# The opening of a two-layer adaLN transformer kernel: modulation as rows of four batches

## The chip, the core and the metric

The kernel runs on one NeuronCore of a Trainium2 chip. The metric is device time in microseconds (us) from the start to the end of one execution. TensorE multiplies matrices into PSUM, VectorE, ScalarE and GpSimd do elementwise work, SyncE issues transfers (DMA). Each engine works through its own list of instructions in order, and waits on semaphores that other engines and transfers raise.

## The reference, cut to what matters

```python
def modulation(c, wmod):                    # c: 4 x 256, wmod: 256 x 1536
    mod = (silu(c) @ wmod).reshape(4, 6, 1, 256)
    sa, ca, ga, sb, cb, gb = (mod[:, i] for i in range(6))
    ga = (2 * (ga >= 0) - 1) * maximum(abs(ga), 0.25)      # a guarded gate
    gb = (2 * (gb >= 0) - 1) * maximum(abs(gb), 0.25)

# layer 0, x: 4 batches x 512 tokens x 256
h = layernorm(x) * (1 + ca) + sa
x = x + ga * causal_attention_16_heads(h)   # ALiBi; its output projection has a bias bo
h = layernorm(x) * (1 + cb) + sb
x = x + gb * gated_ffn(h)                   # 256 -> 1024 -> 256
# layer 1, with its own c and wmod
h = layernorm(x) * (1 + ca) + sa
x = x + ga * windowed_attention_8_heads(h)
h = layernorm(x) * (1 + cb) + sb
x = x + gb * (shared_ffn(h) + top1_of_8_experts(h))
```

## The kernel before, in words

The four batches (`B`) of 512 tokens are four tiles of 128 partitions each (`NT`). Everything up to the first iteration of the loop over batches is the opening; it prepares batch 0 and the constants. The loop runs `a_core` (attention of a batch, with the projections of the next one inside) and `b_all` (feed-forward) per batch. Layer 1 and the experts follow. The order on every engine is the order in which the code is written.

The opening, in its own terms:

- The layer norm of batch 0 (`ln_stats`, `ln_pool`, `ln_apply`): VectorE takes statistics, GpSimd the power to -1/2, VectorE writes four normalised tiles `xhat`. TensorE transposes them (line 1238), ScalarE scales and shifts them into `hT` with `modT`, the modulation's shift and scale as columns.
- The projections of queries and keys (line 1314, four chunks) and of values (line 1321). Each query or key chunk is split into three bf16 parts: ScalarE rounds (lines 564, 567), VectorE takes the residual (line 868), GpSimd the third part (line 436, semaphore `a_p3`).
- `stack`: SyncE copies these parts into the stacked operands `qst` and `kst`, six copies of 128 KB for each of four chunks (line 323). Chunks 0 and 1 serve heads 0 to 7, chunks 2 and 3 heads 8 to 15. Three more rows of `qst`, from row `BIAS_ROW` on, hold ones, which GpSimd writes (line 425).
- The modulation as rows. `mod_rows(u)` (line 1306) multiplies one batch's vector, copied into 128 equal columns (`sc_bc`, line 847), with 2 x 256 columns of `wmod`, so that every partition gets the row: 12 jobs of four products over two PSUM banks. ScalarE copies shifts and scales into `gates_bc` (lines 611, 612). Gates are guarded by ScalarE (half the absolute value, `gate_size`, line 619) and VectorE (`gate_rows`, lines 857 and 859). VectorE multiplies gate and bias into `gabo` (line 940), GpSimd adds it to x (`residual_bias`, line 443).
- The modulation as columns: `mod_columns` (line 1289), copied to `modT` by VectorE (`mod_out`).
- The row maxima of the scores of heads 0 to 7 in batch 0: `max_units` (lines 1336 and 1338) on TensorE, a reduction per unit on VectorE (line 887), then a transpose (`turn_max`, line 1343), three parts by ScalarE, VectorE and GpSimd (`max_parts`, `max_resid`, `third_max_part`, line 448), and three small copies by SyncE (`max_rows`, line 329) into `qst`. The first scores of the loop (line 1379) wait for these copies (`a_mrow0`).
- The feed-forward weights are split into two parts: ScalarE rounds (line 626), GpSimd subtracts (line 458).

SyncE's list in the opening: the constants and weights of the start, 24 stacking copies, x of batches 1 to 3, three feed-forward weights, one store of 16 KB (16 rows of modulation, fetched back much later for layer 1), the three rows of maxima, small weights, and 23 zero fills of 128 KB (line 350).

## Time and profile before

| what | value |
|---|---|
| time, median of 3 runs | 1156.82 us (1153.54 to 1157.23) |
| the profiled execution, whole | 1156.18 us |
| its span, first to last instruction | 1154.5 us |
| mean granted TensorE clock | 0.952 |
| TensorE matmul busy | 1013.9 us, 88% |
| VectorE, ScalarE, GpSimd busy | 50%, 33%, 16% |
| TensorE's share of the chain that ended last | 73% |

A time of the profile counts from the start of the span. One fp32 product of the code is two matmul records on TensorE, a transpose is one. In the rows, L1238 is line 1238 of the kernel before, PE is TensorE, DVE VectorE, ACT ScalarE, POOL GpSimd, and SPq the queue of transfers that SyncE issues. What stands behind an arrow in brackets is what ended the idle time before.

### The profile page before, as it was taken

What the parts mean: (1) busy time and instruction counts of PE and PEld (TensorE: products, weight loads), DVE (VectorE), ACT (ScalarE), POOL (GpSimd) and SP (SyncE); (2) the same over time, 40 slices, a digit from 0 to 9 for tenths busy, and PEclk for the clock granted to TensorE, in tenths of its full rate; (3) what the DMA queues carried; (4) which work ended last, traced back from release to release, by engine and by line L of the source; (5) the groups of instructions that cost most, each with busy time, mean ns of one, the idle gap of its engine ahead of it and who ended that gap; (6) DMA issues with size and microseconds to landing.
All of it is one profiled execution on the core that took longest, in us unless ns stands there. A gap on an engine that the chain in (4) does not pass through costs nothing.

```text
span 1154.5 us, 16748 instructions
## 1 busy us (share of the span) xinstructions
PE 1013.9 (88%) x5843; PEld 705.7 (61%) x5844; DVE 577.8 (50%) x1436; ACT 379.7 (33%) x683; POOL 190.2 (16%) x169
## 2 busy tenths in 40 slices
PE   4878899889988987789999988989989999999990
PEld 3744566456645664576787776867778555666660
DVE  4476554565546652354564573664655452322234
ACT  2235422531253134233542543453454121111110
POOL 4022200020002000002402400410330014000015
PEclk9979989989998999798999989989999999999995
DMA  5951620081009000320000000000030742111104
GB/s 180 152 197 35 80 31 2 1 91 19 1 1 104 5 1 2 146 82 1 1 2 1 19 0 0 0 18 0 0 128 1 284 153 73 37 45 45 45 32 150
DMA packets 44804, 62.45 MB, mean 54 GB/s; under 512 B 7159, under 2 KB 37751, under 8 KB 44375
## 3 DMA queue, kind: packets, MB, share of 16 engines
q1 hardware_dynamic: 42126, 54.73, 20.5%
q0 software_dynamic: 2640, 7.21, 1.9%
q8 instruction: 24, 0.39, 0.1%
q14 instruction: 14, 0.11, 0.0%
HBM read 37.33 MB, written 11.81 MB: 43 GB/s over the span
## 4 chain that ended last, share of the span: by engine, by line
PE 73%; DVE 15%; ACT 5%; issue 4%; POOL 1%; DMA 1%; DVEq 0%; POOLq 0%; ACTq 0%; SPq 0%
PE ps L1265 14%; PE ps L1548 8%; PE ps L1278 7%; PE ps L1722 7%; PE ps L1636 5%; PE ps L1739 3%; PE ps L1336 3%; DVE arena L887 3%; PE ps L1355 3%; PE ps L1536 2%; PE ps L1602 2%; DVE xhat L786 2%; PE ps L1238 2%; PE ps L1379 2%; PE ps L1306 2%
## 5 line engine op out<-in xcount | busy, mean ns | idle before, releaser
L887 DVE TENSOR_REDUCE arena<-ps 128x1 f32<-128x512 f32 (+3 forms) x256 | 119.7, 488 | 51.2 <-PE ps L1338 45.2
L1548 PE MATMUL ps<-arena_parts,gates_bc_parts 128*128 128x512 f32 x384 | 109.9, 408 | 4.2 <-DVE arena L1017 3.8
L583 ACT ACTIVATE arena<-ps 128x1280 f32<-128x1280 f32 x64 | 77.5, 1236 | 96.5 <-PE ps L1381 96.5
L1336 PE MATMUL ps<-arena 99*128 99x512 bf16 (+3 forms) x256 | 80.7, 324 | 16.9 <-DVE arena L887 13.6
L1265 PE MATMUL ps<-arena_parts,gates_bc_parts 128*128 128x512 f32 x256 | 90.4, 444 | 0.8 <-ACT arena_parts L540 0.7
L490 POOL TENSOR_TENSOR rnorm<-ssq,minus_half 128x8 f32<-128x8 f32 x32 | 52.7, 1647 | 229.5 <-DVE ssq L1011 229.5
L791 DVE SCALAR_TENSOR_TENSOR utmp<-ps,gates_bc 128x256 f32<-128x256 f32 x64 | 26.9, 421 | 118.3 <-PE ps L1636 57.1
L1548 PEld LDWEIGHTS ps<-arena_parts,gates_bc_parts 128*128 128x128 f32 x384 | 69.5, 189 | 24.6 <-DVE arena L1017 9.3
L1722 PE MATMUL ps<-arena,gates_bc 128*128 x184 | 82.9, 593 | 0.6 <-ACT gates_bc L740 0.6
L1379 PE MATMUL ps<-arena 102*128 102x512 bf16 (+3 forms) x256 | 65.8, 304 | 5.2 <-ACT arena L583 2.9
L1336 PEld LDWEIGHTS ps<-arena 99*128 99x128 bf16 x256 | 25.6, 100 | 68.7 <-DVE arena L887 40.3
L1008 DVE TENSOR_REDUCE ssq<-arena 128x8 f32<-128x1024 f32 x32 | 39.0, 1220 | 53.8 <-ACT arena L673 53.2
L1636 PE MATMUL ps<-arena,WA 128*128 128x256 f32 x256 | 58.3, 381 | 2.9 <-ACT WA L693 2.9
L1548 PE MATMUL ps<-arena_parts,WA_parts 128*128 128x512 f32 x192 | 59.7, 392 | 0.0
L1190 DVE TENSOR_TENSOR arena<-arena,ps 128x512 f32<-128x512 f32 x23 | 15.8, 688 | 86.2 <-ACT arena L736 86.2
L673 ACT ACTIVATE arena<-ps 128x1024 f32<-128x1024 f32 x32 | 32.9, 1028 | 78.7 <-PE ps L1548 78.7
L1338 PE MATMUL ps<-maskq,identb 128*128 128x128 bf16 x256 | 57.8, 230 | 0.0
L1265 PE MATMUL ps<-arena_parts,WA_parts 128*128 128x512 f32 x128 | 55.5, 465 | 2.2 <-ACT hT L540 2.2
L1265 PEld LDWEIGHTS ps<-arena_parts,gates_bc_parts 128*128 128x128 f32 x256 | 49.4, 208 | 11.8 <-issue 2.3
L1278 PE MATMUL ps<-WA,arena 128*128 128x256 f32 x256 | 56.4, 380 | 0.0
L1265 PE MATMUL ps<-hT,arena 128*128 128x512 f32 x128 | 56.2, 595 | 0.0
L698 ACT ACTIVATE arena<-arena,nmax 128x128 f32<-128x128 f32 x128 | 49.7, 391 | 15.7 <-DVE nmax L995 15.7
(197 smaller groups left out, 1984.5 us busy)
## 6 DMA issues: line engine op xcount, KB each, us to landing
arena<-arena SPq DMA_DIRECT2D x96, 128.0 KB, 6.7
arena<-in_gu SPq DMA_DIRECT2D x8, 1024.0 KB, 14.2
WA<-in_dn SPq DMA_DIRECT2D x8, 512.0 KB, 12.5
routed_rows<-arena SPq DMA_DIRECT2D x23, 128.0 KB, 1.9
gates_bc<-routed_rows SPq DMA_DIRECT2D x23, 128.0 KB, 2.0
routed_out<-gates_bc POOLq DMA_DIRECT2D x23, 128.0 KB, 2.0
x_all<-in_x SPq DMA_DIRECT2D x4, 512.0 KB, 13.3
arena<-in_wkv SPq DMA_DIRECT2D x1, 2048.0 KB
```

What stands on the lines that cost most here:

```text
L490: gp.tensor_tensor(rnorm[:, u % 2, :], ssq[:, u % 2, :], minus_half[:, :], ALU.pow)\
L583: ac.activation(probs[:, h % 8, :], banks(3 * (h % 2), 3)[:, 0:KM], ACT.Exp, scale=float(D0) ** -0.5).then_inc(s["a_exp"], 1)
L698: last = ac.activation(pr1[:, i % 2, hh, :], pr1[:, i % 2, hh, :], ACT.Exp, bias=nmax1[:, i % 2, hh:hh + 1], scale=-1.0, accum_out=rsum1[: ...
L887: v.reduce_max(rowmax[:, h:h + 1, qt], ps[:, banks_of[u % len(banks_of)], 0:(qt + 1) * P], AX_X)\
L1265: last = mm(ps[:, 2 + i + 2 * (f % 3), :], a[:, c, f * P:(f + 1) * P], h[:, c, :], start=(m == 0), stop=(m == n - 1))
L1278: last = mm(ps[:, 6 + t // 2, (t % 2) * E:(t % 2 + 1) * E], gbuf[:, f, t * P:(t + 1) * P], dw[:, f, :], start=(f == 0), stop=(f == nf - 1))
L1336: mm(ps[:, bank, 0:(qt + 1) * P], qst[0:MAX_ROW, h, qt * P:(qt + 1) * P], kst[0:MAX_ROW, h, 0:(qt + 1) * P], start=True, stop=False)
L1338: mm(ps[:, bank, qt * P:(qt + 1) * P], identb[:, :], maskq[:, :], start=False, stop=True)\
L1379: mm(sc[:, at:at + KM_W[kt]], kst[0:STACK, h, kt * P:(kt + 1) * P], qst[0:STACK, h, kt * P:S], start=True, stop=False)
L1548: last = mm(ps[:, bank + half, :], h[:, c, t * P:(t + 1) * P], w[:, c, col + half * 512:col + half * 512 + 512], start=(i == 0), stop=(i = ...
L1636: last = mm(ps[:, 7, 0:E], oT1[:, t % 2, h, :], wo1[:, h, :], start=(h == 0), stop=(h == H1 - 1))
L1722: last = mm(ps[:, 1 + 2 * j + half, :], xsT[:, j, c, :], wgu[:, c, bass.ds(e * (2 * FE) + half * FE, FE)], start=(c == 0), stop=(c == KE - 1))
```

## The change

The rows of modulation of all four batches are made at once, on four partitions: the vectors of the batches are the four columns of weights, and 512 columns of `wmod` stream past. ScalarE and VectorE evict and guard them there, into `mod_row`. SyncE stores the rows in DRAM and broadcasts those that layer 0 needs (gates, and gate times bias) to 128 partitions; the rest are broadcast where the kernel before fetched them too. The shifts and scales of layer 0's second norm and of layer 1's first become columns by eight transposes of `mod_row` instead of eight groups of products. The row maxima of batch 0 now follow the modulation in one piece. GpSimd's ones are written as 32-bit words that hold two bf16 ones, before the layer norm; two other memsets go behind the normalisation. On SyncE the feed-forward weights go between the two halves of the stacking copies, and x of batches 1 to 3 behind the stores and broadcasts. GpSimd's subtractions for the feed-forward weights go ahead of the third part of the maxima, and ScalarE enters the loop only when the stores have landed.

```diff
+TWO_ONES = 1.0 + 2.0 ** -9 - 2.0 ** -16
+        mod_row = ar(21504, 11 * E).rearrange("p (k e) -> p k e", e=E)[0:B]
# SyncE
-            stack(0)
+            stack(0, 0, 2)
+            sp.dma_start(wgate, chunks(wgate_d)).then_inc(s["in_ffn"], 16)
+            sp.dma_start(wup, chunks(wup_d)).then_inc(s["in_ffn"], 16)
+            sp.dma_start(wdown, chunks(wdown_d)).then_inc(s["in_ffn"], 16)
+            stack(0, 2, 4)
+            sp.wait_ge(s["rows_gate"], 3)
+            sp.wait_ge(s["rows_plain"], 4)
+            for dst, first, n in ((gates0_d, ROW_GATE0, 2), (mod_rows_d[:, 0:8 * E], ROW_GATE1, 2),
+                                  (mod_rows_d[:, 8 * E:16 * E], ROW_SC1, 2), (gabo_d, ROW_GABO, 1)):
+                sp.dma_start(dst.rearrange("a (b n) -> (a b) n", b=B),
+                             mod_row[:, first:first + n, :].rearrange("p k e -> p (k e)")).then_inc(s["rows_kept"], 16)
+            max_rows(0, 0)
+            sp.wait_ge(s["rows_kept"], 64)
+            sp.dma_start(gates_flat[:, 0:8 * E], gates0_d.to_broadcast([P, 8 * E])).then_inc(s["gates_in"], 16)
+            sp.dma_start(gabo.rearrange("p b e -> p (b e)"), gabo_d.to_broadcast([P, B * E]))\
+                .then_inc(s["gates_in"], 16)
             for b in range(1, B):
                 sp.dma_start(x_all[:, b * NT * E:(b + 1) * NT * E].rearrange("p (t e) -> p t e", e=E),
                              x_rows[:, b]).then_inc(s["in_x"], 16)
# GpSimd
             gp.memset(minus_half[:, :], -0.5).then_inc(s["pre_pool"], 1)
+            pool.wait_ge(s["pre_pool"], 1)
+            gp.memset(qst_words[BIAS_ROW:MAX_ROW], TWO_ONES).then_inc(s["preset"], 1)
+            pool.wait_ge(s["preset"], 1)
+            ln_pool(0)
+            pool.wait_ge(s["xhat_ready"], NT)
             gp.memset(zero_rows, 0.0).then_inc(s["pre_pool"], 1)
             gp.memset(ones_b[:, :], 1.0).then_inc(s["pre_pool"], 1)
-            pool.wait_ge(s["pre_pool"], 3)
-            ln_pool(0)
-
-            pool.wait_ge(s["ln_rstd"], 1)
-            gp.memset(qst[BIAS_ROW:MAX_ROW], 1.0).then_inc(s["preset"], 1)
...
             third_parts(0)
-            third_max_part(0, 0)
-            pool.wait_ge(s["gabo_done"], 1)
-            residual_bias(0, NT)
-
             for i, (raw, high, low) in enumerate(w0_pieces):
                 pool.wait_ge(s["w_high"], i + 1)
                 gp.tensor_tensor(low, raw, high, ALU.subtract).then_inc(s["w_low"], 1)
+            third_max_part(0, 0)
+            pool.wait_ge(s["gates_in"], 32)
+            residual_bias(0, NT)
# ScalarE
+            for layer in range(2):
+                kinds = mod_kinds(layer)
+                act.wait_ge(s["rows_ps"], layer + 1)
+                ac.activation(gate_size[layer], mod_gates[layer], ACT.Abs, scale=0.5).then_inc(s["size_ready"], 1)
+                if layer == 0:
+                    ac.copy(mod_row[:, ROW_MOD0:ROW_MOD0 + 2, :], kinds[:, 1:3, :]).then_inc(s["rows_plain"], 1)
+                else:
+                    ac.copy(mod_row[:, ROW_MOD1:ROW_MOD1 + 2, :], kinds[:, 0:2, :]).then_inc(s["rows_plain"], 1)
+                    ac.copy(mod_row[:, ROW_SC1, :], kinds[:, 3, :]).then_inc(s["rows_plain"], 1)
+                    ac.activation(mod_row[:, ROW_SC1 + 1, :], kinds[:, 4, :], ACT.Copy, bias=1.0)\
+                        .then_inc(s["rows_plain"], 1)
             act.wait_ge(s["in_ffn"], 48)
...
             max_parts(0, 0)
+            act.wait_ge(s["rows_kept"], 64)
# VectorE
+            def gate_rows(layer):
+                out = mod_row[:, (ROW_GATE0, ROW_GATE1)[layer]:(ROW_GATE0, ROW_GATE1)[layer] + 2, :]
+                dve.wait_ge(s["rows_plain"], (1, 4)[layer])
+                v.tensor_scalar(half_sign[layer], mod_gates[layer], 0.0, 0.5, ALU.is_ge, ALU.subtract)\
+                    .then_inc(s["guard_v"], 1)
...
+            gate_rows(0)
+            dve.wait_ge(s["rows_gate"], 1)
+            v.scalar_tensor_tensor(out=mod_row[:, ROW_GABO, :], in0=mod_row[:, ROW_GATE0, :], scalar=4.0,
+                                   in1=bo_bc[0:B, :], op0=ALU.mult, op1=ALU.mult).then_inc(s["rows_gate"], 1)
+            gate_rows(1)
+            dve.wait_ge(s["modT_ps"], 2)
+            mod_out(0, 6)
+            mod_out(1, 0)
+            head_maxima(0, 0, (0, 1, 4, 5), 0, 32)
+            max_resid(0, 0)
# VectorE, in the loop: before the statistics of the next batch, and before the first residual update
+                    dve.wait_ge(s["in_x"], 16 * (B - 1))
+                dve.wait_ge(s["gates_in"], 32)
# TensorE
+            def mod_rows(layer):
+                first = (2 * E, 0)[layer]
+                for bank in ((0, 1), (2, 3, 4))[layer]:
                     for c in range(KE):
-                        last = mm(ps[:, 2 + u % 2, i * E:(i + 1) * E], sc_bc[:, layer, c, b, :],
-                                  wmod[layer][:, c, lo:hi], start=(c == 0), stop=(c == KE - 1))
-                last.then_inc(s["bc_ps"], 1)
+                        last = mm(ps[0:B, bank, :], scT[:, layer, c, :], wmod[layer][:, c, first:first + 512],
+                                  start=(c == 0), stop=(c == KE - 1))
+                    first += 512
+                last.then_inc(s["rows_ps"], 1)
```

On TensorE, in the kernel before, between the value projection (line 1321) and the loop (line 1379) stand the row products (`arena` 128x256), the column products, two halves of the row maxima and the turn of the maxima:

```order
L1321 MATMUL ps<-WA,hT 128x256 x8
L1306 MATMUL ps<-arena 128x256 [waits s_in_mod1,s_a_r1,s_scbc_done]
L1306 MATMUL ps<-arena 128x256 x7
L1306 MATMUL ps<-arena 128x256 [waits s_bc_sb2]
...
L1289 MATMUL ps<-scT,arena 128x4 x15
...
L1306 MATMUL ps<-arena 128x256 [waits s_bc_sb]
...
L1336 MATMUL ps<-arena 128x512 [waits s_a_stack0]
...
L1343 MATMUL ps<-ident,arena 32x128 [waits s_a_max]
...
L1379 MATMUL ps<-arena 128x512 [waits s_a_mrow0]
```

In the changed kernel the same stretch, with the row products as 4x512 and the transposes of `mod_row` as 128x4:

```order
L1323 MATMUL ps<-WA,hT 128x256 x8
L1298 MATMUL ps<-arena,scT 4x512 [waits s_a_h,s_in_mod1]
L1298 MATMUL ps<-arena,scT 4x512 x3
L1298 MATMUL ps<-arena,scT 4x512 [waits s_in_mod2,s_a_r1]
L1298 MATMUL ps<-arena,scT 4x512 x5
L1308 MATMUL ps<-ident,arena 128x4 [waits s_a_vc,s_rows_plain]
L1308 MATMUL ps<-ident,arena 128x4 x7
L1338 MATMUL ps<-arena 128x512 [waits s_a_stack0,s_a_r1,s_rows_gate,s_preset,s_in_const]
...
L1345 MATMUL ps<-ident,arena 32x128 [waits s_a_max]
...
L1381 MATMUL ps<-arena 128x512 [waits s_a_mrow0]
```

Ten products stand where 48 and 16 stood, none waits for an eviction of an earlier one, and the maxima wait for the last guarded gates.

On SyncE's queue, in the kernel before, from the stacking copies on (`arena<-arena 16x8x512`) to the rows of maxima (`1x32x128`):

```order
L323 DMA arena<-arena 16x8x512 [waits s_a_p3]
L323 DMA arena<-arena 16x8x512 x5
...
L334 DMA x_all<-in_x 128x4x256 x3
L336 DMA WA<-in_wgate 128x2x1024
L337 DMA WA<-in_wup 128x2x1024
L338 DMA WA<-in_wdown 128x8x256
L342 DMA mod_rows_kept<-gates_bc 1x4096 [waits s_bc_sb2,s_bc_sb]
L329 DMA arena<-arena 1x32x128 [waits s_a_m4]
L329 DMA arena<-arena 1x32x128 x2
```

In the changed kernel, from the end of the first half of the stacking copies:

```order
L332 DMA arena<-arena 16x8x512 x5
L342 DMA WA<-in_wgate 128x2x1024
L343 DMA WA<-in_wup 128x2x1024
L344 DMA WA<-in_wdown 128x8x256
L332 DMA arena<-arena 16x8x512 [waits s_a_p3]
...
L350 DMA gates_kept<-arena 4x512 [waits s_rows_plain,s_rows_gate]
L350 DMA mod_rows_kept<-arena 4x512 x2
L350 DMA gabo_kept<-arena 4x256
L338 DMA arena<-arena 1x32x128 [waits s_a_m4]
L354 DMA gates_bc<-gates_kept 128x2048 [waits s_rows_kept]
L355 DMA arena<-gabo_kept 128x1024
L358 DMA x_all<-in_x 128x4x256 x3
```

The weights moved ahead of the second half of the copies, the stores ahead of the maxima, and x of batches 1 to 3 behind all of them and two broadcasts.

## Rows read from the trace of the kernel before

**Rows 1.** The chain of waits, 0 to 110 us: start, length, what.

```profile
8.87 2.73 DVE xhat L786
...
15.89 1.77 DVE xhat L786 x3
```

**Rows 2.** Timeline of TensorE: start, length, engine, line, tiles, shapes, count, idle before.

```profile
7.97 3.58 PE L1289 MATMUL ps<-scT,arena 128*128 128x4 f32 x16 [7.97 <-DMA arena<-in_wmod]
17.79 1.94 PE L1238 MATMUL ps<-ident,xhat 128*128 128x128 f32 x8 [6.25 <-DVE xhat L786]
20.69 8.80 PE L1314 MATMUL ps<-hT,WA 128*128 128x512 f32 x16 [0.96 <-ACT hT L540]
...
32.78 7.07 PE L1306 MATMUL ps<-arena 128*128 128x256 f32 x32
39.69 3.63 PE L1289 MATMUL ps<-scT,arena 128*128 128x4 f32 x32
...
71.72 0.40 PE L1343 MATMUL ps<-ident,arena 128*32 128x128 f32 x1 [0.91 <-DVE arena L887]
...
79.53 0.39 PE L1379 MATMUL ps<-arena 102*128 102x512 bf16 x1 [2.32 <-DVE gates_bc L859]
```

**Rows 3.** Timeline of GpSimd, 0 to 115 us.

```profile
8.89 6.92 POOL L425 MEMSET arena<- 3x8192 bf16 x1
15.87 0.98 POOL L427 MEMSET arena<- 128x1024 f32 x1
...
73.13 0.42 POOL L448 TENSOR_TENSOR arena<-arena 32x128 bf16<-32x128 f32 x1 [39.97 <-ACT arena L574]
...
82.94 9.27 POOL L458 TENSOR_TENSOR WA_parts<-WA,gates_bc_parts 128x1024 fp32r<-128x1024 f32 x4
```

**Rows 4.** Timeline of VectorE, 0 to 115 us.

```profile
54.16 0.69 DVE L857 TENSOR_SCALAR arena<-ps 128x512 f32<-128x512 f32 x1 [0.99 <-ACT arena L619]
...
65.21 6.45 DVE L887 TENSOR_REDUCE arena<-ps 128x1 f32<-128x512 f32 x16
...
99.38 1.41 DVE L762 BATCH_NORM_STATS2 stats<-x_all 128x6 f32 x4
...
108.81 1.37 DVE L786 TENSOR_SCALAR xhat<-x_all,mean,rstd 128x256 f32 x4
```

**Rows 5.** Timeline of ScalarE, 0 to 115 us.

```profile
34.71 0.37 ACT L611 COPY gates_bc<-ps 128x256 f32<-128x256 f32 x1 [2.79 <-PE ps L1306]
...
45.19 0.60 ACT L619 ACTIVATE arena<-ps 128x512 f32<-128x512 f32 x1 [4.64 <-PE ps L1306]
...
68.28 3.89 ACT L626 CAST gates_bc_parts<-WA 128x1024 fp32r<-128x1024 f32 x4 [4.43 <-DMA WA<-in_wdown]
```

**Rows 6.** Timeline of SyncE's issues, 0 to 115 us.

```profile
27.60 15.61 SPq L323 DMA_DIRECT2D arena<-arena  x24
...
73.57 1.84 SPq L329 DMA_DIRECT2D arena<-arena  x3
...
77.84 11.56 SPq L350 DMA_DIRECT2D routed_rows<-arena  x23
100.25 1.78 SPq L329 DMA_DIRECT2D arena<-arena  x3
```

**Rows 7.** Windows: length, busy of PE, PEld, DVE, ACT, POOL; clock, DMA share, GB/s.

```profile
27.00:29.00 2.00, 2.00 (x6) 0.86 (x5) 0.83 (x2) 1.10 (x2) 1.29 (x2) 1.00 0.01 3
31.00:35.00 4.00, 4.00 (x21) 3.51 (x20) 1.64 (x3) 0.91 (x3) 1.45 (x2) 1.00 1.18 123
60.00:64.00 4.00, 4.00 (x24) 2.98 (x21) 2.06 (x6) 0.60 (x1) 0.00 (x0) 0.79 1.01 402
504.00:506.00 2.00, 2.00 (x11) 1.77 (x10) 2.00 (x3) 1.61 (x2) 0.00 (x0) 1.00 0.97 397
```

**Rows 8.** DMA issues, 0 to 110 us: count, size, us from issue to landing.

```profile
arena<-arena SPq DMA_DIRECT2D x6, 8.0 KB, 1.8
```

**Rows 9.** Timeline of TensorE, 515 to 525 us: layer 1's head gates, eight weight columns.

```profile
520.08 3.58 PE L1492 MATMUL ps<-hT,wg 128*8 128x512 f32 x4 [2.52 <-ACT hT L540]
```

More of the change, by code:

```diff
@@ L142, in program @@
         wmod = [ar(15360 + 3072 * i, 3072).rearrange("p (c n) -> p c n", c=KE) for i in range(2)]
-        sc_bc = ar(21504, 2048).rearrange("p (l c b n) -> p l c b n", l=2, c=KE, b=B)
-        guard = [oTs[:, 0, :], oTs[:, 1, :]], [ctx0[:, 0:2, :].rearrange("p t e -> p (t e)"),
-                                               ctx0[:, 2:4, :].rearrange("p t e -> p (t e)")]
+        mod_row = ar(21504, 11 * E).rearrange("p (k e) -> p k e", e=E)[0:B]
+        ROW_GATE0, ROW_MOD0, ROW_MOD1, ROW_GATE1, ROW_SC1, ROW_GABO = 0, 2, 4, 6, 8, 10
+        half_sign = [oTs[0:B, i, :].rearrange("p (k e) -> p k e", e=E) for i in range(2)]
+        gate_size = [ctx0[0:B, 2 * i:2 * i + 2, :] for i in range(2)]
         gT = ar(15360, 4096).rearrange("p (f n) -> p f n", f=8)
@@ L313, in _, with stack @@
                 sp.dma_start(dst, src).then_inc(s["in_const"], 16)
-            sp.dma_start(wmod[1], chunks(wmod1_d)).then_inc(s["in_mod1"], 16)
+            sp.dma_start(wmod[1], chunks(wmod1_d)).then_inc(s["in_mod2"], 16)
             sp.dma_start(w0[3], chunks(wo0_d)).then_inc(s["in_wo0"], 16)
             sp.dma_start(bo_bc, bo_d).then_inc(s["in_wo0"], 16)
-            def stack(b):
-                for i in range(4):
+            def stack(b, first=0, end=4):
+                for i in range(first, end):
                     g, st, pt = i // 2, (qst, kst)[i % 2], (Q_PARTS, K_PARTS)[i % 2]
```

120 lines of the change are left out of this document (36 added, 84 removed).

## The prediction

> **What bounds the kernel now.** I read the page first: TensorE is busy 88% of the span and carries 73% of the chain that ended last, so what runs before its steady loops is paid in full unless something hides it. Then the chain of waits for the first 110 us [rows 1]. It goes through the layer norm of batch 0, the projections, the modulation products with their evictions, and reaches the first key-major scores (line 1379, the start of the loop over batches) at 79.53, after a wait for the last guarded gates [rows 2]. Nothing later than that hangs on the clock of the opening, only on what came before it, so the question is when line 1379 starts, and whether what the change pushes behind it comes in time. For that I read the timeline of each engine and of the DMA issues, and the windows for transfer rates.
>
> **The memset.** In before, GpSimd writes ones into three rows of qst for 6.92 us from 8.89, and VectorE, which started the first of four normalisations at 8.87, gets on with the other three only at 15.89 [rows 1, 3]. The same four instructions take 1.37 us undisturbed [rows 4]. TensorE's transposes wait for them until 17.79 although its earlier work ended at 7.97 + 3.58 = 11.55 [rows 2]. In the change the memset has half as many elements, twice as wide, and stands before the layer norm: it runs from about 1 us and ends between 4.5 (half the elements, half the time) and 8 us (no gain per element). The norm's GpSimd step starts at 7.8, so the worst of the two costs 0.2 us. The four normalisations end at 8.87 + 1.37 = 10.2, and TensorE is then the later one: transposes at 11.6, **6.2 us earlier**. The memsets left over (0.98 us the largest [rows 3]) now run from 10.3 to 12; TensorE wants them at 39.
>
> What this does to the speed of the projections needs a bound. Sixteen records of 512 columns take 8.80 us, 0.55 each, where 256-column ones at 32.78 take 7.07/32 = 0.22, so 0.44 for 512: 1.8 us is lost at the start to records as slow as at the 1.2 GHz level, after an idle 6 us and eight transposes [rows 2]. In the change there is no such idle, only the same work run together, so between 0 and 1.8 us more could come back. I take 0, as the engine's work before the projections is the same.
> The Trainium skill (TensorE: Matmul & The Clock Gate, Part 4: PE-mode transpose) says that transposes do not count as busy for the clock in the way matmuls do. By it the slow start stays and the sum is the one here; without it the sum would be 1.8 us lower. The rows agree so far as they go: the eight transposes were followed by slow records.
>
> **The modulation on four partitions.** Removed: 12 x 4 products of 256 columns, each with a copy of one batch's vector as weights (96 records), the copy that made those weights, and on ScalarE and VectorE an eviction and a two-step guard over 128 partitions for each group; TensorE, ScalarE and VectorE hand two PSUM banks back and forth until 79.3 [rows 2]. Added: 10 products of 512 columns with four columns of weights for all batches at once, so 20 records x 0.44 = 8.8 us. Then eight small transposes of rows into columns, and one pass of each eviction and guard.
>
> The sum along TensorE, all times 6.2 earlier where nothing else changed: the value projection ends at 32.8 - 6.2 = 26.6; layer 0's rows at 30.1, layer 1's at 35.4 (their weights have landed by 20, VectorE's residuals they wait for by 24). ScalarE then does one 512-column Abs, one 512-column copy and two of 256: 0.60 + 0.60 + 2 x 0.37 [rows 5], to 37.4; VectorE's two guard steps, 0.69 each [rows 4], to 38.8. The eight transposes lie beside them (1.94 us for eight full-sized ones [rows 2]), to 39.2. Then 32 score products for the row maxima at VectorE's pace: 16 reductions take 6.45 us [rows 4], so 0.4 + 12.9, to 52.5. From the turn of the maxima (71.72) to the end of GpSimd's third part (73.13 + 0.42) it is 1.83 us [rows 2, 3]: 54.3. Three issues take 1.84 and the last lands 1.8 later [rows 6, 8]: the maxima are in place at **58.0 by this chain**.
>
> **The transfers.** They are queued in another order, and this is what I think ends last. The stacking copies start 6.2 earlier, at 27.60 - 6.2 = 21.4 [rows 6]; the queue is empty until 29 in before, so data moves 1.4 us after the issue [rows 7]. At 123 GB/s a copy of 128 KB takes 1.07 us [rows 7], twelve take 12.8: to 35.6. That serves the maxima at 39. Next the feed-forward weights, 3 MB at 400 GB/s [rows 7] with a ragged end, 9 us: 44.6 (in before ScalarE got them at 68.28 [rows 5]). Then the other twelve copies: 57.4. Behind them the four stores of rows and the three rows of maxima; with 1.8 us for the last landing [rows 8] both are in place at **59.7**. ScalarE may not overwrite the row buffer with exponentials before the stores land, and TensorE may not start without the maxima.
>
> A third chain ends near it: ScalarE's four weight copies (3.89 us together [rows 5]) start at 44.6, GpSimd's four subtractions (9.27 [rows 3]), which now stand ahead of the third part of the maxima in its queue, run from 45.6 to 54.9, the third part ends at 55.3, and issue and landing give 59.0. So three chains end at 58.0, 59.0 and 59.7: line 1379 starts at 59.7 instead of 79.5, **19.8 us earlier**.
>
> **What is late next.** The loads of the other three batches stood ahead of the weights and now stand behind the stores' landing and two broadcasts of 1.5 MB. From 60 on, 3 MB at 390 GB/s (a broadcast of the same kind ran at 397 [rows 7]) is 8 us: 68 to 70. VectorE wants them at 99.38 - 19.8 = 79.6 [rows 4]. The gates' broadcast is wanted by GpSimd's residual, which has until the next maxima at 80. SyncE then issues 23 zero fills, 11.56 us [rows 6], ends at 77 to 79, and has the second group's maxima to issue at 100.25 - 19.8 = 80.5 [rows 6]: covered, but by only 2 us where before had 11. The loop's instructions are otherwise the same, and the added waits in it sit on instructions already there; 0.
>
> Sum against the profiled execution: 1156.18 - 19.8 = 1136.4, which I call 1136.5. The median of the runs shown is 0.6 us above that execution, their spread 3.7.
>
> **Rivals.** First, narrow weights leave TensorE slow. No row of before shows a long run of products with few weight columns: the nearest, four records with eight columns, took 3.58 us, 0.895 each, but after an idle stretch [rows 9]. If all 20 records run at that price the rows take 17.9 instead of 8.8, everything on TensorE's chain is 9.1 later, and line 1379 starts at 58.0 + 9.1 = 67.1: gain 12.4, time 1143.8. If the level falls halfway, 61 to 64: 1138 to 1141. For it: the opening shows half speed after thin work. Against: 32 thin records of the modulation's columns from 39.69 took 0.113 each, half the 0.224 of the same shape at 7.97, so full speed outlived 3.6 us of them [rows 2].
>
> Second, the cover behind line 1379 is too thin: zero fills and late loads hold the second group's maxima, or VectorE's statistics, for 2 to 6 us: 1138.5 to 1142.5.
>
> Third, the projections do start at full speed: TensorE's and the stacking chain both 1.8 earlier, 1134.7.
>
> Fourth, slower than before: the three batches land too late. They sit behind a store, a wait and a broadcast in one queue, and VectorE waits for them in order, so each us after 79.6 is lost. It turns into a loss when they land after 99.4. At the slowest rate shown, 123 GB/s, 3 MB take 25.6 us from 60: 85.6, a loss of 6 and still a gain of 14. So it needs a broadcast slower than any row. Fifth, no change: the 20 us are given back by a wait deeper in the loop; no such wait is visible.
>
> **Chances.** Forecast within 2 us 0.45; narrow weights 0.28; thin cover 0.11; full speed at once 0.10; no change 0.03; slower 0.03. The range runs from 1131.5 (third rival and the runs' spread) to 1145.5 (first rival at its full price and the spread). A difference of under 0.3%, 3.5 us, cannot be told from none here; every case but the last two is beyond that: faster 0.94, within 0.03, slower 0.03.
>
> **What would show it.** In the profile of the changed kernel: the first transposes of the normalised batch at 11.6; the ten row products in 8.8 us from 26.6; ScalarE's first weight copy near 45; the first line of the loop near 60, and at its front the wait for the row of maxima with a stacking copy or GpSimd's subtractions as what ended last. Row products over 0.6 us per record mean the first rival; VectorE's statistics of the second batch waiting for a load mean the second or fourth. The prediction is wrong if the loop starts at 65 or later, or if it starts at 60 and the span still shrinks by less than 15.

## The result, and the profile after

The kernel after takes 1139.01 us (median of 4 runs, 1135.55 to 1140.07) against 1156.49 us for the kernel before in the same comparison (4 runs, 1153.54 to 1157.23): a ratio of 0.9845, 95% interval 0.9822 to 0.9869. It is faster by 17.5 us; the forecast was 1136.5 us in a range of 1131.5 to 1145.5.

| what | before | after |
|---|---|---|
| the profiled execution, whole | 1156.18 us | 1139.61 us |
| its span | 1154.5 us | 1137.6 us |
| mean granted TensorE clock | 0.952 | 0.947 |
| TensorE matmul busy | 1013.9 us, 88% | 998.3 us, 88% |
| first scores of the loop | 79.53 us | 60.76 us |
| second turn of the maxima | 98.50 us | 81.22 us |

Lines of the kernel after differ from those of before by a few: the transposes stand at L1237, the projections at L1316, the row products at L1298, the first scores at L1381. First its timeline of TensorE, which answers to [rows 2]: start, length, engine, line, tiles, shapes, count, idle before.

```profile
8.20 3.57 PE L1288 MATMUL ps<-scT,arena 128*128 128x4 f32 x16 [8.20 <-DMA arena<-in_wmod]
11.63 1.95 PE L1237 MATMUL ps<-ident,xhat 128*128 128x128 f32 x8
14.54 8.52 PE L1316 MATMUL ps<-hT,WA 128*128 128x512 f32 x16 [0.96 <-ACT hT L555]
22.89 3.62 PE L1323 MATMUL ps<-WA,hT 128*128 128x256 f32 x16
26.43 8.75 PE L1298 MATMUL ps<-arena,scT 128*4 128x512 f32 x20
...
52.05 0.40 PE L1345 MATMUL ps<-ident,arena 128*32 128x128 f32 x1 [1.20 <-DVE arena L891]
60.76 0.61 PE L1381 MATMUL ps<-arena 102*128 102x512 bf16 x1 [8.31 <-DMA arena<-arena]
```

Down to the turn of the maxima at 52.05 every row is where the sum put it. The transposes wait for nothing any more and start at 11.63 (forecast 11.6). The twenty records of the row products take 8.75 us from 26.43 (forecast 8.8 from 26.6). Then the idle time stands in the last row: TensorE waits 8.31 us for a transfer before the first scores. Before, that wait was 2.32 us and for VectorE [rows 2].

What ended that wait is read from the chain of waits from 25 to 62 us: start, length, what.

```profile
30.20 16.62 DMA WA<-in_wdown
...
46.85 1.05 ACT gates_bc_parts L636
...
47.97 5.47 POOL WA_parts L470 x3
...
54.87 2.34 POOL WA_parts L470
57.21 0.39 POOL arena L464
...
57.62 0.58 SPq L338
...
58.87 1.85 DMA arena<-arena
...
60.76 0.61 PE ps L1381
```

It is the third chain of the prediction, the one through GpSimd: the third feed-forward weight lands 16.62 us after 30.20, at 46.82; ScalarE copies, GpSimd subtracts four times, and only then does it take up the third part of the maxima (L464), whose operand ScalarE had written at 53.08 + 0.30. The same two engines in their timelines:

```profile
46.85 3.89 ACT L636 CAST gates_bc_parts<-WA 128x1024 fp32r<-128x1024 f32 x4 [10.04 <-DMA WA<-in_wdown]
...
53.08 0.30 ACT L589 CAST arena<-arena 32x128 bf16<-32x128 f32 x1 [0.34 <-DVE arena L896]
56.28 1.28 ACT L598 ACT_TABLE_LOAD   x1 [2.91 <-DMA gabo_kept<-arena]
...
1.04 3.51 POOL L435 MEMSET arena<- 3x4096 f32 x1
...
47.97 9.24 POOL L470 TENSOR_TENSOR WA_parts<-WA,gates_bc_parts 128x1024 fp32r<-128x1024 f32 x4 [21.26 <-ACT gates_bc_parts L636]
57.17 0.42 POOL L464 TENSOR_TENSOR arena<-arena 32x128 bf16<-32x128 f32 x1
```

The table load of ScalarE also dates the stores: they had landed by 56.28, 4.5 us before the scores. So the stacking copies and the stores, which the prediction had last, were not last. The memset took 3.51 us for half the elements of before's 6.92 [rows 3].

The windows behind the turn: start and end, length, busy time of PE, PEld, DVE, ACT and POOL (with records), granted clock, DMA share, GB/s.

```profile
35.00:39.00 4.00, 1.39 (x12) 0.88 (x12) 1.66 (x6) 1.59 (x4) 0.00 (x0) 0.86 0.97 374
39.00:43.00 4.00, 4.00 (x24) 2.24 (x21) 3.83 (x10) 0.00 (x0) 0.00 (x0) 0.50 1.06 366
43.00:47.00 4.00, 3.62 (x24) 1.63 (x22) 4.00 (x12) 0.15 (x1) 0.00 (x0) 0.79 1.16 167
...
55.00:59.00 4.00, 0.00 (x0) 0.00 (x0) 0.00 (x0) 1.28 (x1) 2.59 (x2) 0.50 0.02 6
59.00:63.00 4.00, 2.24 (x12) 1.37 (x12) 0.00 (x0) 0.53 (x1) 0.00 (x0) 0.50 0.60 217
63.00:67.00 4.00, 3.54 (x20) 1.89 (x18) 3.01 (x7) 0.71 (x1) 0.24 (x1) 0.50 0.82 253
67.00:71.00 4.00, 3.72 (x27) 2.16 (x26) 2.86 (x7) 2.22 (x2) 2.12 (x1) 0.80 1.13 343
```

While TensorE waits its granted clock goes to the lower level of its two (0.50, which is 1.2 GHz, from 55), and it stays there for some 7 us after the scores have begun, until the 67 to 71 row. The loop's first stretch goes from the first scores to the second turn of the maxima. That turn in the chain of waits, of before and then of after:

```profile
98.50 0.30 PE ps L1343
```

```profile
81.22 0.30 PE ps L1345
```

The stretch takes 81.22 - 60.76 = 20.46 us; before it took 98.50 - 79.53 = 18.97. So the loop starts 18.77 us earlier, 1.49 is given back in its first stretch, and 17.28 is left at the second turn. The spans differ by 16.9; the other 0.4 us goes later and was not followed up.

### The profile page after: what moved, and what is told of

The parts are those of the page before. It is cut to its first block, busy times and chain, and to the rows that moved or that the text cites. A ratio compares the mean times of both kernels' runs of the same rounds, so it can differ in the third digit from the quotient of the medians.

```text
span 1137.6 us, 16527 instructions
## 1 busy us (share of the span) xinstructions
PE 998.3 (88%) x5743; PEld 685.6 (60%) x5744; DVE 560.3 (49%) x1423; ACT 374.8 (33%) x673; POOL 186.4 (16%) x169
## 4 chain that ended last, share of the span: by engine, by line
PE 72%; DVE 13%; ACT 5%; issue 4%; DMA 3%; POOL 2%; SPq 1%; DVEq 0%; POOLq 0%; ACTq 0%
PE ps L1264 14%; PE ps L1549 8%; PE ps L1277 7%; PE ps L1723 7%; PE ps L1637 5%; PE ps L1740 4%; PE ps L1338 3%; PE ps L1357 3%; PE ps L1537 3%; DVE arena L891 2%; PE ps L1603 2%; PE ps L1381 2%; PE ps L1237 2%; DVE ssq L1007 2%; DVE arena L1016 2%
## 5 line engine op out<-in xcount | busy, mean ns | idle before, releaser
L1381 PE MATMUL ps<-arena 102*128 102x512 bf16 (+3 forms) x256 | 66.6, 306 | 11.2 <-DMA arena<-arena 8.3
L1549 PE MATMUL ps<-arena_parts,WA_parts 128*128 128x512 f32 x192 | 59.7, 392 | 0.0
```

Of the source, the lines that this page charges most:

```text
L1381: mm(sc[:, at:at + KM_W[kt]], kst[0:STACK, h, kt * P:(kt + 1) * P], qst[0:STACK, h, kt * P:S], start=True, stop=False)
L1549: last = mm(ps[:, bank + half, :], h[:, c, t * P:(t + 1) * P], w[:, c, col + half * 512:col + half * 512 + 512], start=(i == 0), stop=(i = ...
```

## The experiments

The theory after the result had three parts. The memset in front is worth about 6 us. The row products are worth the rest, at full speed. And the start of the loop is set by the weights' landing through GpSimd's queue, not by the transfers of the rows. The rivals: SyncE's queue as the last chain, and narrow weights that slow TensorE. A theory on the clock was added after the fourth run. Names of lines in the diffs are those of the kernel they are taken from.

### The memset alone, on the kernel before

```diff
+TWO_ONES = 1.0 + 2.0 ** -9 - 2.0 ** -16
...
+        qst_words = ar(o, 4096)
...
+            pool.wait_ge(s["pre_pool"], 1)
+            gp.memset(qst_words[BIAS_ROW:MAX_ROW], TWO_ONES).then_inc(s["preset"], 1)
+            pool.wait_ge(s["preset"], 1)
+            ln_pool(0)
+            pool.wait_ge(s["xhat_ready"], NT)
             gp.memset(zero_rows, 0.0).then_inc(s["pre_pool"], 1)
             gp.memset(ones_b[:, :], 1.0).then_inc(s["pre_pool"], 1)
-            pool.wait_ge(s["pre_pool"], 3)
-            ln_pool(0)
-
-            pool.wait_ge(s["ln_rstd"], 1)
-            gp.memset(qst[BIAS_ROW:MAX_ROW], 1.0).then_inc(s["preset"], 1)
```

> The kernel before with the memset alone moved: 32-bit words, ahead of the layer norm, the two small memsets behind it. Theory: the whole opening shifts by the 6.2 us by which the transposes start earlier, so the loop starts at 79.5 - 6.2 = 73.3 and the span shrinks by 6 (5.5 to 6.5). Rival: part of it is hidden by loads that do not move, and the loop gains under 4.

Measured: 1151.99 us (5 runs, 1150.78 to 1153.38), ratio 0.9953 (0.9933 to 0.9973), so 5.5 us, with 3.1 to 7.8 by the interval. The median agrees with the theory, the profile does not in full: the execution profiled is the slowest of the five, and its timeline of TensorE shows why.

```profile
11.90 1.95 PE L1241 MATMUL ps<-ident,xhat 128*128 128x128 f32 x8
...
34.71 4.64 PE L1292 MATMUL ps<-scT,arena 128*128 128x4 f32 x32
39.21 7.97 PE L1309 MATMUL ps<-arena 128*128 128x256 f32 x24
...
77.79 0.39 PE L1382 MATMUL ps<-arena 102*128 102x512 bf16 x1 [2.33 <-DVE gates_bc L862]
```

The transposes start 5.89 us earlier, as they should. But the projections behind them take 9.70 us where they took 8.80, the 32 thin products 4.64 where they took 3.63 [rows 2], and the 24 records behind those 0.33 us each instead of 0.22. The window from 34.90 to 39.20 has a granted clock of 0.76, that from 39.20 to 47.40 has 0.71. The first scores come at 77.79, only 1.74 earlier, where 73.3 was expected. In this execution the slower records of the projections and of the modulation took back most of what the memset had given; how the four faster ones went is not seen.

### The change with the old memset

The same edit the other way round, on the kernel after.

```diff
-            gp.memset(qst_words[BIAS_ROW:MAX_ROW], TWO_ONES).then_inc(s["preset"], 1)
-            pool.wait_ge(s["preset"], 1)
-            ln_pool(0)
-            pool.wait_ge(s["xhat_ready"], NT)
             gp.memset(zero_rows, 0.0).then_inc(s["pre_pool"], 1)
             gp.memset(ones_b[:, :], 1.0).then_inc(s["pre_pool"], 1)
+            pool.wait_ge(s["pre_pool"], 3)
+            ln_pool(0)
+            pool.wait_ge(s["ln_rstd"], 1)
+            gp.memset(qst[BIAS_ROW:MAX_ROW], 1.0).then_inc(s["preset"], 1)
```

> The changed kernel with the memset as before (bf16, behind the norm's GpSimd step). Theory: the gain of the memset adds to that of the rest, so the loop starts 6 us later than 60.8, near 67, and the span grows by 6. Rival: with the modulation short, the memset's stall is covered by something else (the loads of the weights, the transfer queue), and under 3 comes back.

Measured: 1144.57 us (4 runs, 1144.14 to 1145.9), ratio 0.9896 (0.9876 to 0.9916): 5.6 us more than after by the medians, 5.9 by the ratios. Transposes at 17.20, first scores at 66.45, which is 5.69 later than after. So the medians put the memset at 5.5 to 5.9 us in either surrounding, with 2 to 3 us of doubt to either side by the intervals; of the two profiles only the one on the kernel after shows it whole at the start of the loop. The rest of the 17.5, some 12 us, is left for the modulation and the new orders together, which no run here takes apart.

### The third part of the maxima ahead of the subtractions

```diff
             third_parts(0)
+            third_max_part(0, 0)
             for i, (raw, high, low) in enumerate(w0_pieces):
                 pool.wait_ge(s["w_high"], i + 1)
                 gp.tensor_tensor(low, raw, high, ALU.subtract).then_inc(s["w_low"], 1)
-            third_max_part(0, 0)
```

> The changed kernel with GpSimd's third part of the first maxima ahead of its four subtractions for the feed-forward weights. Theory (the subtractions end last): the third part runs at 53.5 and the three rows of maxima land at 57.5, so the loop starts 3.2 us earlier, at 57.5. Rival (the queue of transfers ends last): the rows of maxima still land behind the stacking copies and stores, and the loop starts at 60 or later.

Measured: 1136.1 us (4 runs, 1135.87 to 1136.7), ratio 0.9821 (0.9803 to 0.984); by the two ratios 2.8 us less than after. GpSimd and ScalarE in its timelines, and the first scores:

```profile
55.04 0.42 POOL L464 TENSOR_TENSOR arena<-arena 32x128 bf16<-32x128 f32 x1 [26.52 <-ACT arena L589]
55.43 9.24 POOL L471 TENSOR_TENSOR WA_parts<-WA,gates_bc_parts 128x1024 fp32r<-128x1024 f32 x4
...
57.68 1.28 ACT L598 ACT_TABLE_LOAD   x1 [2.72 <-DMA gabo_kept<-arena]
...
58.64 0.61 PE L1381 MATMUL ps<-arena 102*128 102x512 bf16 x1 [4.61 <-DMA arena<-arena]
```

The turn came later in this execution (53.74, its projections took 10.18 us), yet the scores start at 58.64: 4.90 after the turn instead of 8.71. With after's turn that would be 52.05 + 4.90 = 56.95, where 57.5 was expected. The stores land at 57.68, later than in after, and still do not hold the scores. That is against the transfers as the last chain, and for GpSimd's queue.

### The row products twice

Each row product is issued a second time. The second pass begins with `start` and so builds the sum anew: the rows keep their value, and TensorE has twice the products.

```diff
-                    for c in range(KE):
+                    for c in (*range(KE), *range(KE)):
```

> The changed kernel with each of the ten row products done twice, 8.75 us more on TensorE ahead of the maxima, result unchanged. Theory: TensorE's chain is 3.8 us ahead of GpSimd's at the third part (53.4 against 57.2), so the loop starts only about 5 us later, near 65.8. Rival (TensorE's chain sets the start): the full 8.75 later, near 69.5. If narrow weights let the clock fall in a longer run, the second half shows records of 0.85 us and the loop starts 4 to 8 us later still.

Measured (one run): 1144.27 us, span 1142.4. The timeline of TensorE, and a window in the middle of them:

```profile
27.08 17.33 PE L1298 MATMUL ps<-arena,scT 128*4 128x512 f32 x40
...
65.92 0.61 PE L1381 MATMUL ps<-arena 102*128 102x512 bf16 x1 [4.60 <-DMA arena<-arena]
...
38.00:44.00 6.00, 6.00 (x15) 1.13 (x13) 0.00 (x0) 0.00 (x0) 0.00 (x0) 1.00 1.06 367
```

Forty records take 17.33 us, 0.433 each, and the clock is at 1.00 in the window. So four columns of weights do not slow TensorE, whether for 9 or for 17 us. The start moves by 5.16 us and not by 8.6: the turn is at 61.03, the subtractions were over by 49.46 + 9.26 = 58.72, and now TensorE's chain is last, 4.89 from turn to scores as in the run above.

### The weights behind all stacking copies

```diff
             stack(0, 0, 2)
+            stack(0, 2, 4)
             sp.dma_start(wgate, chunks(wgate_d)).then_inc(s["in_ffn"], 16)
             sp.dma_start(wup, chunks(wup_d)).then_inc(s["in_ffn"], 16)
             sp.dma_start(wdown, chunks(wdown_d)).then_inc(s["in_ffn"], 16)
-            stack(0, 2, 4)
```

> The changed kernel with the three feed-forward weights behind both halves of the stacking copies. Theory: the weights land about 57 instead of 46.9, ScalarE's copies, GpSimd's subtractions and the third part of the maxima follow at the same distances, and the loop starts 10 us later, near 71; time near 1149. Rival (the queue of transfers sets the start): weights and copies together take the same time, so the loop starts within 2 us of 60.8.

Measured (one run): 1152.88 us, span 1150.9. ScalarE, GpSimd and TensorE in their timelines:

```profile
59.17 3.89 ACT L636 CAST gates_bc_parts<-WA 128x1024 fp32r<-128x1024 f32 x4 [20.74 <-DMA WA<-in_wdown]
...
69.49 0.42 POOL L464 TENSOR_TENSOR arena<-arena 32x128 bf16<-32x128 f32 x1
...
73.08 0.61 PE L1381 MATMUL ps<-arena 102*128 102x512 bf16 x1 [19.38 <-DMA arena<-arena]
```

The start was expected near 71 and the time near 1149. The start came at 73.08, because the weights landed later than worked out (59.17 for 57); from there the step is exact. They are available 59.17 - 46.85 = 12.32 us later than in after, and the scores start 73.08 - 60.76 = 12.32 us later. That is the same chain, moved as a whole.

### Products that only keep TensorE busy, with and without the third part first

Behind the first turn stand products of 512 columns whose result nobody reads: 11 of them on the kernel with the third part first, 18 on the kernel after.

```diff
             turn_max(0, 0)
+            for _ in range(11):
+                mm(ps[:, 4, :], identb[:, :], parts[:, 0, 0, :], start=True, stop=True)
```

> The third part ahead of the subtractions, and eleven products of 512 bf16 columns on TensorE behind the turn of the maxima, into a bank that nobody reads before it is overwritten. Theory (a cold clock after the idle costs 1.5 us at the start of the loop): the rows of maxima land at the same time as without the fill, the first stretch of the loop, from its first scores to the turn of the second group's maxima, takes 19.0 instead of 20.3, and the time falls by 1.3 against the same kernel without the fill. Rival (late loads and zero fills lengthen that stretch): it stays at 20.3.

> The changed kernel with eighteen such products behind the turn of the maxima, and nothing else changed. Theory: the loop still starts 8.7 us behind the turn of the maxima, its first stretch takes 19.0 instead of 20.5, and the time falls by 1.5 to 1137.5. Rival: the stretch stays at 20.5 and the time at 1139, or the fill delays the loop's start.

Measured with the third part first: 1133.23 us (4 runs, 1132.28 to 1136.67), ratio 0.9807 (0.9773 to 0.9841). Measured on the kernel after: 1137.97 us (4 runs, two near 1135.7 and two near 1140.3), ratio 0.9831 (0.9795 to 0.9867), which can't be told from after. The profile of the second is of its slowest run; how the two near 1135.7 went is not seen, and after's own four runs spread as far. First the one, then the other, in the timeline of TensorE with a window behind each:

```profile
52.34 4.22 PE L1475 MATMUL ps<-arena,identb 128*128 128x512 bf16 x11
57.13 0.39 PE L1381 MATMUL ps<-arena 102*128 102x512 bf16 x1 [0.57 <-DMA arena<-arena]
...
57.00:61.00 4.00, 3.19 (x26) 1.82 (x26) 2.40 (x5) 2.20 (x2) 4.00 (x3) 1.00 0.88 314
```

```profile
52.83 5.58 PE L1475 MATMUL ps<-arena,identb 128*128 128x512 bf16 x18
62.03 0.39 PE L1381 MATMUL ps<-arena 102*128 102x512 bf16 x1 [3.62 <-DMA arena<-arena]
...
62.00:66.00 4.00, 3.51 (x19) 1.83 (x20) 1.87 (x4) 1.24 (x1) 0.00 (x0) 0.59 0.99 343
```

Where the filling reaches to within 0.57 us of the scores, the clock is at 1.00 behind them and the first stretch takes 74.97 - 57.13 = 17.84 us. Where it stops 3.62 us short, the scores begin quickly (0.39 us for the first) but the clock falls behind them (0.59), and the stretch takes 19.85 us. The late loads and the zero fills run beside this stretch in both, as in after, so it is not they that lengthen it. The 1.5 us that after gives back is the clock's: measured against 17.84, an estimate, after pays 2.6 us for it, and before, whose window from 82 to 86 us reads 0.57, paid 1.1. In these two profiles the filling pays in full where it reaches the end of the wait, and 0.6 us where it does not. The interval of the first of the two times overlaps with that of the third part first alone; the gain of its first stretch, 19.93 - 17.84 = 2.09 us, is shown by the profile, not by the times.

### A filling at the start, with the third part first

Four products on a memset buffer (eight records) stand ahead of TensorE's first work.

```diff
+            v.memset(hT[:, 0, :], 0.5).then_inc(s["d_lc"], 1)
...
+            pe.wait_ge(s["d_lc"], 1)
+            for _ in range(4):
+                mm(ps[:, 5, :], hT[:, 0, 0:P], hT[:, 0, :], start=True, stop=True)
             pe.wait_ge(s["in_mod0"], 16)
```

> The third part ahead of the subtractions, and four fp32 products of 512 columns on TensorE before the first loads land, on a tile that VectorE sets to a constant, into a bank that is overwritten later. Theory (the first projections are slow because TensorE starts at its lower level): the sixteen records of the query and key projections take 7 us instead of 8.5 to 10.2, the sixteen thin records before them 1.8 instead of 3.6 if the level holds, and the time falls by 1.5 to 4. Rival: the thin records and the transposes bring the level down again, the projections still take 8.5 or more, and the time stays, or grows by what the fill holds up.

Measured: 1131.72 us (4 runs, 1130.53 to 1132.52), ratio 0.9783 (0.9752 to 0.9814). In its profile the thin products take 1.95 us (3.57 in after), the sixteen records of the projections 7.10 us, 0.44 each (8.52 in after), and the turn comes at 48.39. The scores start at 54.94, 6.55 behind the turn. Two new things hold them. ScalarE's weight copies (45.54 + 3.89) now hold up its copies of the maximum, which stand behind them, by 0.6 us, and from the end of the third part (50.72) to the scores it takes 4.22 us, where it took 3.17 in after and 3.18 with the third part first. The last row of the maxima takes 2.89 us from issue to landing, 1.85 in after, and the stores ahead of it land at 54.50: now the transfers are last, by 1.04 us.

### The weights last, and nothing of the maxima behind them

The edit of the weights last, the third part first, and on ScalarE the copies of the maximum ahead of the copies of the weights:

```diff
+            max_parts(0, 0)
             act.wait_ge(s["in_ffn"], 48)
             for raw, high, low in w0_pieces:
                 ac.copy(high, raw).then_inc(s["w_high"], 1)
-            max_parts(0, 0)
```

> The three weights are issued behind both halves of the stacking copies (as in the run with the weights last), and now the group's third part of the maximum stands ahead of GpSimd's four subtractions, with ScalarE's two copies of the maximum ahead of its four copies of the weights, so nothing of the maximum waits for a weight on any engine. What is left of the weights is their packets, 3 MB between the last stacking copy and the three issues of the maxima. Theory (GpSimd's chain out of the way, the transfers are the next bound, all of them drained in the order of issue): the weights land near 59 as in the run with the weights last, the maxima's packets stand behind them, and the loop starts at 59.5 to 61, with a time of 1136 to 1139. Rival (only the GpSimd chain ever mattered, small transfers pass the large ones): the turn at about 53 plus 4.9 us as with the third part first gives a start of 57.5 to 58.5, with a time of 1134 to 1136. If the weights were to matter in a way not yet seen, as in the run with the weights last, the start would be near 73 and the time near 1152.

Measured (one run): 1136.35 us, span 1134.5. Between both forecasts of the start: 58.75. The turn was at 51.77, earlier than the 53 that both had reckoned with, so what counts is the distance: 6.98 us from turn to scores, and 5.16 from the end of the third part (53.59), 2.0 more than the 3.17 where no transfer is in the way. The last row of the maxima takes 3.83 us from issue to landing, 1.85 in after, and the weights land at 57.98, right before the scores. So what stands ahead of the maxima in the queue does hold them, by about 2 us, and no longer by 12; that it is the weights' packets fits, but stores stand between the two and were not taken apart from them. The start is 0.75 us under the theory's range and 0.25 over the rival's; by the distance the theory's mechanism is there, with a smaller size than reckoned.

### All four edits

Third part first, ScalarE's order as above and the filling at the start, each as shown, and 18 products behind the turn:

```diff
             turn_max(0, 0)
+            for _ in range(18):
+                mm(ps[:, 4, :], identb[:, :], parts[:, 0, 0, :], start=True, stop=True)
```

> Four edits together: the third part of the maximum ahead of GpSimd's subtractions, ScalarE's copies of the maximum ahead of its copies of the weights, TensorE's start fill of eight products, and 18 products of 512 columns behind the first group's turn. Against the run with the third part first and the start fill (start of the loop 54.94, next turn 75.63, 20.69 us apart, TensorE at 0.50 from 54 to 62; 1131.7 us): the third part should come 0.9 us earlier, at 49.3 to 49.5. Theory: the transfers (stacking copies, stores, maxima) now end last, so the start of the loop stays at 54 to 55 whatever GpSimd does, but the stretch behind it takes 17.5 to 18.5 us at full clock, as the 17.84 with the third part first and the fill; next turn 72 to 73, time 1128 to 1129.5. Rival (the maximum's chain on ScalarE and GpSimd still ends last): the start moves with the third part to 53.9 or below and the time to below 1128. Rival (the fill ends too early and the clock falls again before the scores, as with the fill alone, 3.62 us idle and a first stretch of 19.85): next turn near 75, time near 1131.5.

Measured: 1131.1 us (5 runs, 1128.4 to 1132.49), ratio 0.9786 (0.9761 to 0.9812): no better than the kernel with the third part first and the filling at the start, which has two of the edits. The step on the first stretch is as the theory had it, 74.80 - 56.94 = 17.86 us. The start is not: 56.94 instead of 54 to 55. In the timeline of TensorE the filling runs right up to it, with no wait between:

```profile
51.59 5.52 PE L1478 MATMUL ps<-arena,identb 128*128 128x512 bf16 x17
56.94 0.38 PE L1381 MATMUL ps<-arena 102*128 102x512 bf16 x1
```

The last row of the maxima was issued at 54.22 and took 2.3 us at most, so it had landed by 56.5: the filling overran the wait, by 0.4 us or more. The larger part of the delay is that the turn came at 51.25 and not at 48.39. Its windows on TensorE's start, below those of the kernel with two of the edits, have the reason:

```profile
10.00:13.00 3.00, 1.74 (x11) 1.28 (x12) 0.24 (x2) 1.45 (x2) 1.45 (x4) 1.00 1.15 296
13.00:16.00 3.00, 3.00 (x8) 1.33 (x7) 0.69 (x1) 0.96 (x2) 0.00 (x0) 1.00 1.01 305
```

```profile
10.00:13.00 3.00, 1.72 (x10) 1.26 (x9) 0.53 (x4) 1.55 (x2) 1.56 (x4) 0.65 1.16 281
13.00:16.00 3.00, 2.91 (x4) 1.39 (x5) 0.00 (x0) 0.00 (x0) 0.00 (x0) 0.50 0.99 333
```

TensorE has the same instructions up to there in both. In the one execution the clock stayed at 1.00 through the transposes and the projections took 7.10 us; in the other it fell to 0.50 and they took 9.41. So each of these two kernels is 23 to 25 us faster than before (2.1 to 2.2% by the ratios) and some 7 us faster than after; which of the two is better is open.

### All runs together

Start is the first score product, turn the transpose of the maxima, weights the start of ScalarE's first weight copy; stretch is from the start to the second turn, rest from the second turn to the end of the span. All from the profiled executions, in us.

| kernel | turn | weights | start | wait of TensorE | stretch | rest |
|---|---|---|---|---|---|---|
| before | 71.72 | 68.28 | 79.53 | 2.32 | 18.97 | 1056.0 |
| memset alone | 68.91 | | 77.79 | 2.33 | 19.98 | 1053.9 |
| after | 52.05 | 46.85 | 60.76 | 8.31 | 20.46 | 1056.4 |
| memset back | 57.61 | 52.53 | 66.45 | 8.44 | 20.40 | 1056.3 |
| third part first | 53.74 | 45.53 | 58.64 | 4.61 | 19.93 | 1055.7 |
| rows twice | 61.03 | 48.34 | 65.92 | 4.60 | 20.34 | 1056.1 |
| third part first, filled | 52.22 | 46.33 | 57.13 | 0.57 | 17.84 | 1055.3 |
| after, filled | 52.64 | 48.11 | 62.03 | 3.62 | 19.85 | 1056.7 |
| weights last | 53.41 | 59.17 | 73.08 | 19.38 | 20.61 | 1057.2 |
| weights last, maxima first | 51.77 | 57.98 | 58.75 | 6.59 | 19.73 | 1056.0 |
| third part first, start filled | 48.39 | 45.54 | 54.94 | 6.26 | 20.69 | 1054.3 |
| all four edits | 51.25 | 52.38 | 56.94 | | 17.86 | 1054.3 |

Two constants explain the starts. With the third part behind the subtractions, the start is the weights plus 13.91: after, memset back (52.53 + 13.91 = 66.44), after filled (62.02) and weights last (73.08) all fit to 0.01. With the third part free, it is the turn plus 4.90: third part first, rows twice (65.93) and the filled one (57.12) fit to 0.01. The last three rows lie 0.8 to 2.1 us above the turn plus 4.90; in the first two of them the last row of the maxima took 3.83 and 2.89 us to land, in the third the filling ran up to the scores. (In the last row the weight copies start behind the copies of the maximum, not on the landing.) The rest is the same within 3.3 us in all twelve.

## Why the prediction held in time, and which steps missed

**The opening up to the maxima held.** Transposes at 11.63 for 11.6; row products 8.75 us for 8.8; ScalarE done with the rows at 36.81 for 37.4; guards at 38.23 for 38.8; the turn at 52.05 for 52.5. The memset's lower bound (half the elements, half the time) was the right end. The worth of the memset, 6.2 us, came out at 5.5 when put in alone and 5.6 to 5.9 when taken out, by medians that leave 2 to 3 us of doubt.

**Which chain ends last: missed.** The prediction had three chains within 1.7 us, with the transfers last at 59.7. The transfers were done earlier than that (stores landed by 56.28), and the chain through GpSimd, put at 59.0, was last at 60.76. The term that was off in it is the weights' landing: 46.85 instead of 44.6, so 2.25 us; the way from there to the scores took 13.91 instead of 14.4, as the prediction counted the issue of the last row twice (issue and landing were put at 3.64 us, and the scores came 3.17 behind the third part). The step took 3 MB at the peak rate with a short tail. The windows show 374 and 366 GB/s, then 167 at a DMA share of 1.16: it looks as if a part of the engines had gone on to the second half of the stacking copies while the others still carried weights. The stores fit that, which had landed by 56.28 where the copies ahead of them were put at 57.4. That the tail has this cause was not tested apart. The Trainium skill (DMA: Bandwidth & Descriptors, Queues, rings and completion order) has each DMA engine take up its own ring in order, while transfers need not complete in the order of their issue; these windows agree, and by it the last weight can land later than the bytes alone say and the copies behind it sooner. The landing itself varied from 45.53 to 48.34 among the profiled executions with this order of the queue and the memset in front.

**The clock behind the wait: missed.** The prediction said that nothing later than the first scores hangs on the opening's clock. It did: the change trades a busy TensorE for a wait of 8.31 us, and the stretch behind it was 1.49 us longer than before. The filled kernel shows the cause, 17.84 us where the clock stays up. These two misses have one sign, and with 0.4 us lost later they are the 2.9 us between the 19.8 forecast and the 16.9 measured: 1.0 at the start, 1.5 in the first stretch, 0.4 behind.

**The projections' speed: the choice of 0 was near, and the question is an open one per execution.** They took 8.52 us against 8.80 before, within the bound of 0 to 1.8. But the same sixteen records took 8.51 to 10.18 us among the unfilled kernels of this study: the bound should have reached to the other side too. With the start filled, the clock fell behind the transposes in one execution and stayed up in the other. So these runs do not decide on the rule of the Trainium skill (TensorE: Matmul & The Clock Gate, Part 4: PE-mode transpose) that the prediction set beside its choice.

**Narrow weights** (0.28): refuted, 0.4375 us per record in after and 0.433 over forty. The row with eight columns after an idle stretch [rows 9] did not price the columns but, as it seems, the idle 2.52 us before it; the prediction's row against it, the thin products at full speed, was the better guide, although thin products did lose the clock in the run with the memset alone.

**The thin cover** (0.11): it was as thin as put and it held. SyncE's timeline of after:

```profile
67.42 13.03 SPq L366 DMA_DIRECT2D routed_rows<-arena  x23
82.96 1.78 SPq L338 DMA_DIRECT2D arena<-arena  x3
```

The zero fills end at 80.45, the second group's maxima are issued at 82.96: 2.5 us, forecast 2. VectorE's statistics of the second batch start at 82.09 right behind its own work, with no wait for the late loads, so the slower rival had no ground either.

The sum came within 2.5 us of the median for a reason that deserves care: three chains so close together that it mattered little which was last. That part is luck, and the time alone would not have told: 1139.01 lies outside the 2 us that got 0.45, and inside the 1138.5 to 1142.5 of the thin cover and the 1138 to 1141 of narrow weights with the level falling halfway. The profile rules these two out. Two figures of the prediction do not come out of its own terms: the transfers' 59.7 is 57.4 + 1.8 = 59.2 with no term for the rest, and the range with the whole spread of 3.7 would be 1131.0 to 1147.5. Neither decides anything here. The experiments moved the chains apart.

## What to carry to other kernels

Where two or three chains end within a couple of us, the order inside one engine's queue decides: ask of each in-order engine whether a short instruction on the path stands behind long ones that nobody needs yet. Here one line moved on GpSimd was worth 2.8 us, and it is the line that the change itself had put behind the subtractions, which are wanted only much later. And when a change turns work on TensorE into waiting, charge the stretch behind the wait at the lower clock level for a few us; the products that fill such a wait must reach its end (3.62 us short they bought 0.6 us here, 0.57 us short 2.1) and not run past it.

## What the runs showed of the hardware

- How long TensorE had waited made little difference to what the lower clock cost behind it. With 0.57 us of idle time before the scores, or with the filling up to them, the first stretch took 17.84 and 17.86 us; with idle times from 2.3 to 19.4 us it took 18.97 to 20.69, in no clear order of their length.
- The time of the kernel before goes with the mean granted clock of the run. Of its 24 runs beside the experiments, all with a clock of 0.953 or more took 1153.18 to 1156.36 us, and all with 0.952 or less took 1156.53 to 1160.24; its profiled execution stands on the border, 1156.18 us at 0.952. The Trainium skill (TensorE: Matmul & The Clock Gate, Part 1: The HAM clock gate) says that the number of slow products at a start varies from run to run of one kernel; the projections of the two kernels with the start filled, 7.10 and 9.41 us behind the same instructions of TensorE, agree.
- The granted clock of a window can read 1.00 while the records run at the slow rate: the thin products of after took 3.57 us, those with a filling before them 1.95 and 1.84, and the window of 8 to 10 us reads 1.00 in all three. At the very start the lengths of the records tell more than the clock column.
- GpSimd's memset went by elements and not by bytes: 6.92 us for 8192 two-byte elements on each of three partitions [rows 3], 3.51 for 4096 four-byte ones.
